# First FFN of a macaron block on one core: the first chunk gets an instruction order of its own, with four up-times-silu products held in SBUF

### What is the reference?

```python
def ffn(x):                       # x: 4096 tokens x 128, after a layer norm
    scores = sigmoid(x @ gate_kernel)                 # 16 experts
    # 2 of 4 groups by the sum of their top two (scores + gate_bias), then top 4 experts,
    # combine = those weights / their sum * 2.5, zero elsewhere
    inter = silu(einsum('nh,ehm->enm', x, w_gate)) * einsum('nh,ehm->enm', x, w_up)
    y = einsum('ne,enh->nh', combine, einsum('enm,emh->enh', inter, w_down))
    return y + (silu(x @ sw_gate) * (x @ sw_up)) @ sw_down
x = x + 0.5 * ffn(layernorm(x))
x = x + linear_attention(layernorm(x))                # 16 heads, 64 random features
x = x + 0.5 * ffn(layernorm(x))
```

### What was edited?

Only chunk 0 of the first FFN is written anew, as `first_chunk` on each engine. VectorE takes up times silu of blocks 1 to 4 into `up_staged` (the SBUF of `exp_k`) rather than back into PSUM, and multiplies by the combine weights later. ScalarE takes the silus of blocks 0 and 1 before chunk 1's `x_hi_part`, and the high part of block 1 comes after the silu of block 8. TensorE makes the gates and ups of blocks 0 and 1 in a row and has one down (block 0) before the gate of block 5 and the next (block 1) after the gate of block 8.

```diff
+        up_staged = [exp_k[:, b * CT:(b + 1) * CT] for b in range(STAGED)]
 # GpSimd
+                def first_chunk():
+                    rstd_of(2, TILES)
+                    shift_of(2, TILES, 0)
+                    lo_part(0, 0)
+                    x_lo_part(2, 2)
+                    for j in range(1, BLOCKS - 1):
+                        lo_part(j, j)
 # ScalarE
+                def first_chunk():
+                    silu(2)
+                    hi_part(0, 0)
+                    silu(3)
+                    silu(4)
+                    ln_apply(2, 2 * CT, 0)
+                    silu(5)
+                    silu(6)
+                    x_hi_part(2, 2, 2)
+                    silu(7)
+                    silu(8)
+                    hi_part(1, 1)
+                    weights_copy(1)
+                    hi_part(2, 2)
+                    scores(2)
+                    for j in range(3, BLOCKS - 1):
+                        hi_part(j, j)
...
             scores(0)
+            nc.scalar.preload_act_table_set("silu_and_others")
+            silu(0)
+            silu(1)
+            nc.scalar.preload_act_table_set("sigmoid_and_others")
             x_hi_part(1, 1, 1, T0[:])
 # VectorE
+                def staged(j):
+                    dve.wait_ge(silu_done, j + 1 + SILU_CREDIT)
+                    dve.wait_ge(u_ready, j + 1)
+                    tt(up_staged[j - 1], UP_BANKS[j % 3], silu_g[:, (j - 1) % 4], ALU.mult).then_inc(s_used, 1)
+                def weighted(j, up):
+                    dve.wait_ge(s_used, j + S_CREDIT)
+                    dve.wait_ge(cw_loaded[(j - 1) // 2], 32)
+                    dve.wait_ge(gated_lo_done, j + 1 - 3 + QL_CREDIT)
+                    tt(gated[:, j % 3], up, cw[:, j - 1], ALU.mult).then_inc(gated_done, 1)
+                def first_chunk():
+                    dve.wait_ge(w_lo_ready[2], 1)
...
+                    tt(gated[:, 0], UP_BANKS[0], silu_s[:], ALU.mult).then_inc(gated_done, 1)
+                    staged(1)
+                    route_scores(1)
+                    dve.wait_ge(x_loaded, 48)
+                    ln_stats(2, 2 * CT, TILES)
...
+                    staged(4)
+                    route_inverse(1, steps)
+                    route_others(1, steps)
+                    weighted(1, up_staged[0])
+                    route_kept(1, steps)
+                    route_weights(1, steps)
+                    for j in range(2, STAGED + 1):
+                        weighted(j, up_staged[j - 1])
+                    for j in range(STAGED + 1, BLOCKS):
...
+                        tt(up, up, silu_g[:, (j - 1) % 4], ALU.mult).then_inc(s_used, 1)
+                        weighted(j, up)
 # TensorE
+                def first_chunk():
...
+                    gate_product(0, cols)
+                    pe.wait_ge(w_lo_ready[1], 1)
+                    up_block(0, cols)
+                    gate_product(1, cols)
+                    up_block(1, cols)
+                    gate(2)
+                    transpose_x(1, T0[:], TILES)
+                    up_block(2, cols)
+                    pe.wait_ge(sfc_ready, 1)
+                    logits(1)
+                    transpose_combine(0)
+                    gate(3)
+                    scores_to_tokens(1)
+                    pe.wait_ge(gated_done, 1 + Q_CREDIT)
+                    up_block(3, cols)
+                    gate(4)
+                    pe.wait_ge(s_used, 1 + S_CREDIT)
+                    up_block(4, cols)
...
+                    down(0, 0)
+                    gate(5)
+                    pe.wait_ge(s_used, 2 + S_CREDIT)
+                    up_block(5, cols)
+                    pe.wait_ge(sfc_ready, 2)
+                    transpose_x(2, T1, TILES)
+                    gate(6)
+                    pe.wait_ge(s_used, 3 + S_CREDIT)
+                    up_block(6, cols)
+                    logits(2)
+                    gate(7)
+                    pe.wait_ge(s_used, 4 + S_CREDIT)
+                    up_block(7, cols)
+                    gate(8)
+                    down(1, 1)
+                    transpose_combine(1)
+                    down(2, 2)
+                    pe.wait_ge(gated_done, 5 + 1 + Q_CREDIT)
+                    up_block(8, cols)
...
+                    gate_product(0, slice(CT, 2 * CT))
+                    down(3, 3)
+                    scores_to_tokens(2)
+                    down(4, 4)
+                    down(5, 5)
```

More of the change, by code:

```diff
@@ L293, in last @@
             return isinstance(a, int) and a == ROWS - 1
+        STAGED = 4
+        up_staged = [exp_k[:, b * CT:(b + 1) * CT] for b in range(STAGED)]
         def block_of(j):
@@ L530, in chunk @@
                             ln_apply(LN_ATT + 2, 2 * BT, 2)
-                chunk(0, False, True)
+                def first_chunk():
[5 more added lines that the diff above has]
+                        lo_part(j, j)
+                if f0 == 0:
+                    first_chunk()
+                else:
+                    chunk(0, False, True)
                 with pool.Fori(1, CHUNKS - 3) as c:
@@ L678, in chunk @@
                         else:
-                            if j == 1 and not prev and f0 == 0:
-                                act.wait_ge(w_lo_ready[1], 1)
                             act.wait_ge(s_used, m0 + (j - 4 + S_CREDIT))
@@ L705, in chunk @@
                             ln_apply(c + (ln0 + 2), (c + 2) * CT, c + shift0(f0))
-                chunk(0, False, True, True)
+                def first_chunk():
[15 more added lines that the diff above has]
+                        hi_part(j, j)
+                if f0 == 0:
+                    first_chunk()
+                else:
+                    chunk(0, False, True, True)
                 with act.Fori(1, CHUNKS - 2) as c:
@@ L717, in ffn, with silu @@
                     y_copy(f0 + CHUNKS - 1)
+            def silu(j):
+                act.wait_ge(g_ready, j + 1)
+                if j == 0:
+                    nc.scalar.activation(silu_s[:], pG[:, 0], ACT.Silu).then_inc(silu_done, 1)
+                else:
+                    if j == 1:
+                        act.wait_ge(w_lo_ready[1], 1)
+                    act.wait_ge(s_used, j - 4 + S_CREDIT)
+                    nc.scalar.activation(silu_g[:, (j - 1) % 4], pG[:, j % 2], ACT.Silu).then_inc(silu_done, 1)
             def x_t_copy(a, bank=T2):
@@ L998, in chunk @@
                         up = UP_BANKS[j % 3]
-                        if j == 0 and not prev and f0 == 0:
-                            dve.wait_ge(w_lo_ready[2], 1)
                         dve.wait_ge(silu_done, n0 + (j + 1 + SILU_CREDIT))
@@ new lines, in first_chunk @@
+                def first_chunk():
+                    steps = Steps(dve, route_step, ROUTE_STEPS)
+                    dve.wait_ge(w_lo_ready[2], 1)
+                    dve.wait_ge(silu_done, 1 + SILU_CREDIT)
+                    dve.wait_ge(u_ready, 1)
+                    tt(gated[:, 0], UP_BANKS[0], silu_s[:], ALU.mult).then_inc(gated_done, 1)
[3 more added lines that the diff above has]
+                    ln_stats(2, 2 * CT, TILES)
+                    route_pairs(1, steps)
+                    route_group_sum(1, steps)
+                    staged(2)
+                    route_compare(1, steps)
+                    route_equal(1, steps)
+                    route_rank(1, steps)
+                    route_masked(1, steps)
+                    staged(3)
+                    route_top(1, steps)
+                    route_sum(1, steps)
+                    route_guard(1, steps)
+                    staged(4)
[7 more added lines that the diff above has]
+                    for j in range(STAGED + 1, BLOCKS):
+                        up = UP_BANKS[j % 3]
+                        dve.wait_ge(silu_done, j + 1 + SILU_CREDIT)
+                        dve.wait_ge(u_ready, j + 1)
+                        tt(up, up, silu_g[:, (j - 1) % 4], ALU.mult).then_inc(s_used, 1)
+                        weighted(j, up)
+                    route_scores(2)
+                    dve.wait_ge(x_loaded, 64)
+                    ln_stats(3, 3 * CT, TILES)
@@ L1318, in ffn, with gate_product, up_block @@
             def ffn(f0, ln0):
+                def gate_product(k, gate_cols):
+                    b = block_of(k)
+                    three_passes(pG[:, k % 2], w_block(w_hi, 0, b), w_block(w_lo, 0, b), x_hi[:, gate_cols],
+                                 x_lo[:, gate_cols]).then_inc(g_ready, 1)
+                def up_block(j, cols):
+                    b = block_of(j)
+                    three_passes(UP_BANKS[j % 3], w_block(w_hi, 1, b), w_block(w_lo, 1, b), x_hi[:, cols],
+                                 x_lo[:, cols]).then_inc(u_ready, 1)
@@ new lines, in first_chunk, with gate @@
+                def first_chunk():
+                    cols = slice(0, CT)
+                    def gate(k):
+                        pe.wait_ge(silu_done, k - 1 + SILU_CREDIT)
```

(26 more changed lines are left out.)

### What does the profiler show before the change?

How to read it: one execution, slowest core, us unless ns; L and a number is a source line. 1 busy time by engine, 2 the same in 40 slices (tenths; PEclk the granted TensorE clock), 3 DMA queues, 4 the chain that set the end, 5 groups by cost and what they waited for, 6 DMA issues and landing times.

```text
span 503.8 us, 11604 instructions
## 1 busy us (share of the span) xinstructions
PE 469.7 (93%) x3120; PEld 374.9 (74%) x3120; DVE 401.1 (80%) x1209; ACT 382.5 (76%) x771; POOL 285.1 (57%) x319
## 2 busy tenths in 40 slices
PE   0699999999999999999999999779999999999995
PEld 0467787787877777888888887656877878778783
DVE  4587888988878777788888886678889888897763
ACT  4367877878685488999999998648778787796552
POOL 3567676766785773323232234536767667676554
PEclk9989999999999999999999999899999999999999
DMA  6084672561724430000000000024725627447251
GB/s 207 24 189 133 130 169 48 121 133 40 167 72 98 101 71 1 2 2 0 0 0 0 0 3 1 1 70 101 171 68 122 157 57 167 105 106 168 72 124 42
DMA packets 25600, 40.83 MB, mean 81 GB/s; under 512 B 3288, under 2 KB 8800, under 8 KB 25568
## 3 DMA queue, kind: packets, MB, share of 16 engines
q1 hardware_dynamic: 25136, 38.69, 33.1%
q10 hardware_dynamic: 432, 1.77, 0.9%
HBM read 37.83 MB, written 2.62 MB: 80 GB/s over the span
## 4 chain that ended last, share of the span: by engine, by line
PE 72%; DVE 9%; issue 7%; ACT 4%; POOL 4%; DMA 3%; POOLq 0%; SPq 0%; DVEq 0%; ACTq 0%
PE pG L1275 6%; PE pG L1276 5%; PE pG L1277 5%; PE pY L1275 5%; PE pY L1277 5%; PE pY L1276 5%; PE T L1491 4%; PE pU L1275 3%; PE pU L1277 3%; PE pU L1276 3%; PE pG L1516 3%; PE pU L1552 3%; PE pG L1507 3%; PE pU L1530 3%; PE pC L1275 2%
## 5 line engine op out<-in xcount | busy, mean ns | idle before, releaser
L496 POOL TENSOR_TENSOR gated_lo<-gated,gated_hi 128x512 fp32r<-128x512 f32 x144 | 186.1, 1296 | 80.7 <-ACT gated_hi L588 80.4
L588 ACT ACTIVATE gated_hi<-gated 128x512 fp32r<-128x512 f32 x144 | 91.0, 632 | 67.0 <-DVE gated L1013 65.8
L683 ACT ACTIVATE silu_g<-pG 128x512 f32<-128x512 f32 x128 | 75.7, 591 | 2.3 <-PE pG L1277 2.0
L1007 DVE TENSOR_TENSOR pU<-pU,silu_g 128x512 f32<-128x512 f32 x80 | 55.9, 699 | 20.4 <-PE pU L1277 16.3
L1275 PE MATMUL pG<-x_hi,w_hi 128*128 (+1 forms) x144 | 65.3, 453 | 4.9 <-ACT silu_s L677 2.6
L1013 DVE TENSOR_TENSOR gated<-pU,cw 128x512 f32<-128x512 f32 x80 | 55.3, 692 | 9.4 <-issue 3.5
L1275 PE MATMUL pY<-gated_hi,w_hi 128*128 128x512 f32 x144 | 56.8, 395 | 2.0 <-POOL gated_lo L496 2.0
L1276 PE MATMUL pG<-x_lo,w_hi 128*128 (+1 forms) x144 | 57.4, 398 | 0.0
L1277 PE MATMUL pG<-x_hi,w_lo 128*128 (+1 forms) x144 | 57.3, 398 | 0.0
L1277 PE MATMUL pY<-gated_hi,w_lo 128*128 128x512 f32 x144 | 56.4, 392 | 0.0
L1276 PE MATMUL pY<-gated_lo,w_hi 128*128 128x512 f32 x144 | 56.2, 390 | 0.0
(11 more groups left out here) (154 smaller groups left out, 1139.3 us busy)
## 6 DMA issues: line engine op xcount, KB each, us to landing
cw<-combine_rows SPq DMA_DIRECT2D x128, 256.0 KB, 5.6
X<-x_dram SPq DMA_DIRECT2D x8, 256.0 KB, 2.7
out_dram<-X SPq DMA_DIRECT2D x8, 256.0 KB, 2.1
exp_k<-wall_dram ACTq DMA_DIRECT2D x1, 576.0 KB, 4.8
silu_g<-wall_dram ACTq DMA_DIRECT2D x1, 576.0 KB, 6.1
gated<-wall_dram ACTq DMA_DIRECT2D x1, 576.0 KB, 7.6
combine_rows<-cwt SPq DMA_DIRECT2D x16, 32.0 KB, 1.8
wqkv_sb<-wqkv_dram SPq DMA_DIRECT2D x1, 192.0 KB, 6.7
```

The costliest lines, as they stand in the source:

```text
L496: nc.gpsimd.tensor_tensor(gated_lo[:, j % 3], gated[:, j % 3], gated_hi[:, j % 3].bitcast(F32), ALU.subtract).then_inc(gated_lo_done, 1)
L588: return nc.scalar.activation(o, i, ACT.Copy)
L683: nc.scalar.activation(silu_g[:, (j - 1) % 4], pG[:, j % 2], ACT.Silu).then_inc(silu_done, 1)
L1007: tt(up, up, silu_g[:, (j - 1) % 4], ALU.mult).then_inc(s_used, 1)
```

### What were the times without the change?

| | before |
|---|---|
| median of 3 runs | 503.49 us (503.46 to 506.15) |
| profiled execution | 505.59 us, span 503.8 us, granted clock 0.993 |
| PE busy | 469.7 us (93%) |
| VectorE / ScalarE / GpSimd busy | 401.1 (80%) / 382.5 (76%) / 285.1 (57%) us |
| chain that ended last | PE 72%, DVE 9%, issue 7%, ACT 4%, POOL 4%, DMA 3% |

### What was predicted before the run?

TensorE is busy without a gap from 44 us, so the moment chunk 0 ends was taken to decide. Down 5 ending 2.6 us later plus 0.7 us for the clock gave 503.5 + 3.3 = 506.8 us, range 502.8 to 510.0.

### Did it help?

Slower: a run takes 1.5% more time than it did.

The changed kernel takes 513.39 us (median of 4 runs, 511.41 to 514.04) against 504.82 us for the kernel before (4 runs, 503.46 to 508.05). The ratio is 1.0149, with a 95% interval of 1.0108 to 1.019: 1.5% slower, where 0.7% slower was forecast. The two medians alone stand 1.7% apart; the four executions of the kernel before spread over 4.6 us. The profiled execution took 513.72 us, its span is 511.9 us (503.8 before) and its mean granted clock 0.978 (0.993 before).

What follows compares the result with a forecast made beforehand.

Steps and rivals of the forecast that it cites:

- forecast 3.3: End of chunk 0: 2.6 us later from the chain of downs plus 0.7 us for the clock, 3.3 us in all.
- the start of the sum: The time of the kernel before, taken as 503.5 us, to which 3.3 us were added.
- TensorE gains a lead and hands it back: Chunk 0: early silus remove a 2.16 us wait, TensorE runs five or six products ahead, then down 0 waits until near 28 us.
- The chain of downs: Chunk 0 after the silu of block 8: five downs at GpSimd's 1.28 us pace, down 5 ending near 47.1 us.
- the price of the clock: Chunk 0 from 36 us: TensorE about half idle, its clock may fall as before; 0.7 us added.
- the 2.6 us forecast for the waits: End of chunk 0: down 5 ends near 47.1 us, 2.6 us later than before, ahead of any clock cost.

### Why was the prediction wrong?

The main cause of the slowdown is that the high parts come late on ScalarE, block 1's first of all. The change puts that one on ScalarE behind the silu of block 8, 8.6 us after VectorE began the weighted product that it reads (29.45 to 38.01 us). Its low part and down 1 follow from it, block 2's high part stands behind down 1 and the copy of the next weights, and TensorE waits 2.55 and 2.22 us with nothing else to do. With the high parts of blocks 1 to 3 put into ScalarE's idle stretches, and two low parts ahead of the next chunk's x_lo on GpSimd, the staging and all else unchanged, chunk 1 started at 44.53 us as before the change (44.55) instead of 50.06, and the kernel took 506.74 us, ratio 1.0009 (0.9982 to 1.0036). These moves were made together: that the late parts are the cause is shown, that block 1's high part weighs most is read from the chain of waits.

Point by point:

- The forecast was 506.8 us and the kernel took 513.39. The profiled execution is 6.9 us above the forecast: 2.2 us of that are chunk 0 (5.5 us longer, forecast 3.3), 2.6 us come later in code that the change leaves alone, and 2.1 us are the start of the sum, 503.5 us, where the profiled execution before took 505.59 and the median of 23 is 505.07.
- That TensorE gains a lead and hands it back was right. The wait for the silu of block 0 (2.16 us) vanished, and down 0 started at 28.14 us, where 28 was forecast.
- The chain of downs, which the forecast let go at GpSimd's pace, was right in kind. The high part of block 1 followed the silu of block 8; its low part started at 38.70 us (forecast 37.0), low part 2 ended at 43.25 us (41.6), low part 3 at about 45.35 (43.8).
- The step that failed is the price of the clock, put at 0.7 us in all. TensorE's clock stood at 0.5 twice in chunk 0: from about 28 to 31.5 us, after it had stood idle for 2.2 us ahead of down 0, and from about 41.7 to 48.4 us, from within the second of the two long waits on. The first stretch held back the silu of block 8, which started at 37.51 us; with 29 extra passes in TensorE's three waits, whose output nobody reads, the clock stayed at 1.0 and it started at 36.33 us, although down 0 started 0.34 us later there. In the second TensorE itself, not GpSimd, set the pace of the last downs: low part 3 was ready at about 45.35 us, and down 3 started only at 47.32. With the extra passes chunk 1 started at 47.62 us. The clock's share was therefore 2.4 us (2.9 with the 0.4 us by which that trace ran late before its first extra pass); the remaining 3.1 (2.6) us are near the 2.6 us forecast for the waits. The kernel before has a stretch of 3.4 us at 0.5 in chunk 0 too, so what the change adds is the stretch of 6.7 us. The Trainium skill (TensorE: Matmul & The Clock Gate, Part 1: The HAM clock gate) holds that the default state is throttled and that activity releases the throttle. The trace agrees in that the clock returned to 1.00 at 31.5 and 48.4 us after nearly unbroken passes. Not each wait lowered it: the passes after the wait of 2.55 us, at 40.02 us, still ran at 1.00.
- A second step that failed is the tacit one that a shift of chunk 0 costs its own length and no more. The lag grew from 5.67 to 6.15 us near 185 us and from 6.20 to 8.25 us past 325 us, in unaltered code. The first growth is a longer wait of VectorE for combine weights brought by DMA, 1.12 us instead of 0.75; in the kernel before with 24 extra passes after chunk 0, a bare delay, that wait was 2.24 us and the lag grew from 5.70 to 7.27 us, so it does not need the reordering. The second growth was a clock of 0.72 over 324 to 338 us where the same instructions had 0.94 before. The trace with the bare delay has no such loss, and that kernel's median, 511.09 us, is 2.3 us below the changed kernel's; whether the loss comes with the shift, with the reordering or by chance stays open. Without any change, 8 of 23 executions of the kernel before, those with a mean clock of 0.984, took 505.38 to 508.73 us, the others 503.3 to 505.6. The same section of the Trainium skill says that the monitor's window is free-running and not reset when a kernel starts; the three clocks of 0.72, 0.94 and 1.00 for the same instructions in three kernels agree with that, though no run here isolates it.
- The late low part of block 0 is a contributor, not the main cause. Ahead of the rstd of chunk 2 it let down 0 start at 25.64 us and cleared the first low-clock stretch, and chunk 1 started at 46.53 us, 3.5 us sooner, of which some 0.7 us stood there ahead of the moved part; the two waits of 2.55 and 2.22 us stayed as they were. The kernel took 510.35 us, ratio 1.0102 (1.0067 to 1.0138), more than the 2 us that its trace lags at chunk 1; that trace is of its shortest execution (506.46 us).

### What carries over to other kernels?

When an engine is allowed to run ahead, follow the slowest helper behind it to its next input: work that this helper can already do must be issued where its engine idles, not after the lead is used up, since each late hand-off serialises the rest of the chain. Price an idle wait of TensorE at its length plus, where the clock falls, the slower passes after it; here 2.4 us on top of 3.1. A trace is one execution: see where in the spread of all of them it stands before its lag is taken for the kernel's. A lead that is won early in a stage is worth nothing if the last products of the stage still end at the pace of another engine.

### What did the runs show of the hardware?

VectorE's 128x64 operation on two SBUF inputs, `stack<-norm,stack`, took 0.23 us when it started 0.17 us ahead of GpSimd's `gated_lo`, and 1.30 us when it started 0.04 or 0.05 us after it, ending just after GpSimd's 1.26 us operation (185.94 + 1.30 = 187.24 against 187.15 us). This held in every trace: 0.22 or 0.23 us in three kernels, 1.30 us in three (the changed one, the one with extra passes in the waits, the one with the delay). The lag in these three grew by 0.5, 1.2 and 1.6 us near 185 us, but 0.40, 1.09 and 1.48 us of that stood there before this operation, with the wait for the DMA; it added some 0.1 us. The Trainium skill (SBUF — State Buffer, SBUF: two separate sides) says that VectorE with two SBUF inputs and GpSimd contend for a shared port pair, whole instructions at a time, whoever starts first; the rows agree. The same operation can so differ by 1 us from one kernel to the next, far from the change, and cost the kernel a tenth of that.

The write of 32 KB to HBM landed 1.8 us after its issue in four kernels and 2.7 and 3.0 us after it in the two whose TensorE ran extra passes; no run shows why.

The kernel with 29 more matmuls was faster (508.3 us) than the same kernel without them (513.39 us).
